# The first stage of a binary convolution with spectral token mixing: two image pairs interleaved chunk by chunk, x kept by fours of tokens, batch norm applied by ScalarE

## What was changed

The order of TensorE's chunks in the first program is a new list, in which chunks of the two pairs alternate, and the lists of ScalarE, VectorE and GpSimd are rewritten to go with it. ScalarE applies scale and bias of the batch norm to each convolution chunk in its PSUM bank, where it had added the bias to all of x; VectorE then adds x in a plain addition and writes the sum in another order, groups of four tokens together, which the later steps read ("x_turned"). The branch matrices are weighed by ScalarE and summed by GpSimd, where VectorE did both in one operation each. The signs of the weights move from ScalarE to VectorE; the folding of one set of squares by GpSimd is gone, so VectorE sums all of them in full. x is loaded in smaller first parts, the small inputs go through ScalarE's queue, and eight matmuls on zeroed data run ahead of the first chunk. In the second program three pairs of buffers lie in x[1], and the output is written to a buffer of its own.

```diff
-FOLDED = 1
...
+X_PARTS = ((1, 1, 2, 3), (4, 3))
 HALF_TOP = 14
+
+WARM_FIRST = 8
...
+def in_groups(x):
+
+    return x[:, 0:TOK].rearrange("p (g b a) -> p g b a", b=NB, a=ACH)
+
+
+def add_tokens(vector, x, q, c, bank):
+    v = in_groups(x[q])[:, c]
+    return vector.tensor_tensor(v, bank[:, 0:ACH * NB].rearrange("p (a b) -> p b a", a=ACH), v, ALU.add)
...
+IMAGE_ORDER = """
+cen 0 0 4; wt 0 0 2; cen 0 5 6; conv 0 0 0; tx 0 0 5; cen 1 0 0; tx 0 6 6; conv 0 1 1; filt 0 0 0;
+tx 0 7 7; cen 1 1 1; conv 0 2 2; cen 1 2 3; filt 0 1 1; cen 1 4 4; conv 0 3 5; cen 1 5 5; conv 0 6 6;
+cen 1 6 6; filt 0 2 3; conv 1 0 0; tr 0 0 0; tx 1 0 3; tr 0 1 2; tx 1 4 6; conv 1 1 1; tx 1 7 7;
+tr 0 3 7; conv 1 2 2; xt 0 0 0; conv 1 3 6; v 0 0 2; tr 1 0 2; xt 0 1 1; tr 1 3 7; v 0 3 3; z 0 0 3;
+xt 0 2 2; z 0 4 6; xt 0 3 4; z 0 7 7; xt 0 5 6; z 1 0 2; xt 0 7 7; z 1 3 7
+"""
+
+
 def image_chunks():
-
-    def all_of(kind, q=0):
-        return [(kind, q, c) for c in range(COUNT[kind])]
-
-    cen, conv = all_of("cen", 0), all_of("conv", 0)
-    order = cen[:4] + all_of("filt") + cen[4:] + all_of("wt") + all_of("tx", 0)
-    order += conv[:4] + all_of("cen", 1) + conv[4:] + all_of("tx", 1) + all_of("tr", 0) + all_of("v")
-    order += all_of("conv", 1) + all_of("tr", 1) + all_of("z", 0)
-    z, turned = all_of("z", 1), all_of("xt", 0)
-    order += turned[0:2]
-    for c in range(NTOK):
-        order += z[c:c + 1] + turned[c + 2:c + 3]
+    order = []
+    for entry in IMAGE_ORDER.split(";"):
+        kind, q, first, last = entry.split()
+        order += [(kind, int(q), c) for c in range(int(first), int(last) + 1)]
...
+        x_turned = [keep["x_turned0"], x[0]]
...
+            def load_x(q, n):
+                part = slice(CW * sum(X_PARTS[q][:n]), CW * sum(X_PARTS[q][:n + 1]))
+                sp.dma_start(x[q][:, part], x_pairs[q][:, part]).then_inc(x_loaded[q][n], 16)
...
-            sp.dma_start(ident_center[:].rearrange("p k n -> p (k n)"), d["c_ident_center"]
-                         ).then_inc(loaded["const"], 16)
-            sp.dma_start(phi_in[:], d["phi"]).then_inc(loaded["phi"], 16)
-            load_x(0, 0)
-            sp.dma_start(mix[:, 0:2 * NBR], d["mix"]).then_inc(loaded["mix"], 16)
-            sp.dma_start(conv_in[:], d["conv"]).then_inc(loaded["conv"], 16)
-            load_x(0, 1)
-            sp.dma_start(s1_in[:], d["c_step1"]).then_inc(loaded["s1"], 16)
-            sp.dma_start(s2_in[:], d["c_step_last"]).then_inc(loaded["s2"], 16)
+            for n in range(len(X_PARTS[0])):
+                load_x(0, n)
+            sp.dma_start(s1_in, d["c_step1"]).then_inc(loaded["s1"], 16)
+            sp.dma_start(s2_in, d["c_step_last"]).then_inc(loaded["s2"], 16)
             sp.dma_start(rows[:], d["c_rows"]).then_inc(loaded["rows"], 16)
-            load_x(1, 0)
-            load_x(1, 1)
+            for n in range(len(X_PARTS[1])):
+                load_x(1, n)
...
-                    mm = nc.tensor.matmul(bank[0:NB, 128 * j:128 * j + 128], x[q][:, ACH * c + j:TOK:NA],
+                    mm = nc.tensor.matmul(bank[0:NB, 128 * j:128 * j + 128], in_groups(x_turned[q])[:, c, :, j],
...
+                pe.wait_ge(normed, c // 2 + 1)
...
+            pe.wait_ge(warm_ready, 1)
+            for _ in range(WARM_FIRST):
+                nc.tensor.matmul(ring_b[:, 3, :], warm[:, 0:128], warm, start=True, stop=True)
...
-            def add_bias(q):
-
-                act.wait_ge(ready["cen"], until("cen", q, NCONV - 1))
+            def scale_and_shift(q, c):
+
                 act.wait_ge(bn_done, 1)
-                nc.scalar.activation(x[q][:], x[q][:], ACT.Identity, bias=bn_out[:, 1:2]).then_inc(biased, 1)
-
-            def weigh_first():
-                act.wait_ge(loaded["m"], 16 * NBR)
-                act.wait_ge(weight_ready, 1)
-                nc.scalar.activation(branch[0], branch[0], ACT.Copy, scale=weight[:, 0:1]).then_inc(first_weighed, 1)
+                act.wait_ge(ready["conv"], until("conv", q, c))
+                bank = bank_of("conv", q, c)[:, 0:CW]
+                nc.scalar.activation(bank, bank, ACT.Identity, bias=bn_out[:, 1:2], scale=bn_out[:, 0:1]
+                                     ).then_inc(shifted, 1)
+
+            def scale_branch(n):
+                if n == 0:
+                    act.wait_ge(loaded["m"], 16 * NBR)
+                    act.wait_ge(weight_ready, 1)
+                nc.scalar.activation(branch[n], branch[n], ACT.Copy, scale=weight[:, n:n + 1]
+                                     ).then_inc(branch_scaled, 1)
...
+            act.dma_start(ident_center[:].rearrange("p k n -> p (k n)"), d["c_ident_center"]).then_inc(loaded["const"], 16)
+            act.dma_start(conv_in[:], d["conv"]).then_inc(loaded["conv"], 16)
+            act.dma_start(mix[:, 0:2 * NBR], d["mix"]).then_inc(loaded["mix"], 16)
+            act.dma_start(phi_in, d["phi"]).then_inc(loaded["phi"], 16)
+            for c in range(0, 2):
                 save_centered(0, c)
+            exponentials()
+            for c in range(2, 4):
+                save_centered(0, c)
             square_root(0, bn[:, 11:12], bn[:, 5:6])
+            for c in range(4, 7):
                 save_centered(0, c)
+            scale_and_shift(0, 0)
+            for c in range(0, 6):
                 save_turned(0, c)
+            squares(0, 0)
+            save_turned(0, 6)
+            scale_and_shift(0, 1)
+            save_turned(0, 7)
+            save_centered(1, 0)
+            squares(0, 1)
+            scale_and_shift(0, 2)
+            for c in range(0, 2):
+                scale_branch(c)
+            scale_and_shift(0, 3)
+            save_centered(1, 1)
+            scale_branch(2)
+            scale_and_shift(0, 4)
+            save_centered(1, 2)
+            scale_and_shift(0, 5)
+            scale_branch(3)
+            token_root(0)
+            save_centered(1, 3)
+            scale_and_shift(0, 6)
+            for c in range(4, 7):
                 save_centered(1, c)
+            scale_and_shift(1, 0)
...
+            def add_branch(n):
+                pool.wait_ge(branch_scaled, n + 1)
+                if n > 1:
+                    pool.wait_ge(weighed, n - 1)
+                nc.gpsimd.tensor_tensor(branch[0], branch[n], branch[0], ALU.add).then_inc(weighed, 1)
+
+            def add_last_branch():
+                pool.wait_ge(branch_scaled, NBR)
+                pool.wait_ge(weighed, NBR - 2)
+                for dst, part in ((chosen, delays), (branch[0], plus_minus)):
+                    nc.gpsimd.tensor_tensor(dst[:, part], branch[NBR - 1][:, part], branch[0][:, part], ALU.add
+                                            ).then_inc(weighed, 1)
...
+            clear_matrices()
+            powers()
+            for c in range(1, 3):
+                add_branch(c)
+            add_last_branch()
+            for c in range(0, 4):
+                scale_by_root(0, c)
...
+            def sign_conv_w(half):
+
+                w = w_raw[half, :].rearrange("o (i t) -> o t i", t=9)
+                link(nc.vector.tensor_scalar(w_diag[half, :, half], w, 0.0, None, ALU.is_lt))
+                nc.vector.scalar_tensor_tensor(w_diag[half, :, half], w, 0.0, w_diag[half, :, half],
+                                               ALU.is_gt, ALU.subtract).then_inc(signed, 1)
...
-            def weigh_matrices():
-
-                dve.wait_ge(weight_ready, 1)
-                dve.wait_ge(first_weighed, 1)
-                for n in range(1, NBR - 1):
-                    link(nc.vector.scalar_tensor_tensor(branch[0], branch[n], weight[:, n:n + 1], branch[0],
-                                                        ALU.mult, ALU.add))
-                for dst, part in ((chosen, delays), (branch[0], plus_minus)):
-                    link(nc.vector.scalar_tensor_tensor(dst[:, part], branch[NBR - 1][:, part], weight[:, NBR - 1:NBR],
-                                                        branch[0][:, part], ALU.mult, ALU.add))
...
                 terms = square[:, 4 * h:4 * h + 4, :].rearrange(groups, n=CH)
-                if n == FOLDED:
-                    dve.wait_ge(folded, h + 1)
-                    terms = terms[:, :, 0:CH // 2]
-                else:
-                    dve.wait_ge(squared, 2 * n + h + 1)
+                dve.wait_ge(squared, 2 * n + h + 1)
                 nc.vector.tensor_reduce(stat[n][:, 0, 32 * h:32 * h + 32], terms, AX, ALU.add).then_inc(summed, 1)
 
...
             def residual(q, c):
-                if c == 0:
-                    dve.wait_ge(biased, q + 1)
-                dve.wait_ge(ready["conv"], until("conv", q, c))
-                v = x[q][:, CW * c:CW * c + CW]
-                nc.vector.scalar_tensor_tensor(v, bank_of("conv", q, c)[:, 0:CW], bn_out[:, 0:1], v,
-                                               ALU.mult, ALU.add).then_inc(saved["conv"], 1)
+                dve.wait_ge(shifted, until("conv", q, c))
```

(166 more changed lines are left out.)

163 lines of the change are left out of this document (66 added, 97 removed).

## What the kernel has to compute

```python
# x: (32, 64, 56, 56)
x = x + _L0_conv_ref(_ln_c(x), ...)         # norm over channels, then:
#   out = conv3x3(sign(x_n), scale * sign(w)); out = batchnorm(out); out + x_n
t = _to_tokens(x)                           # 3136 tokens of 64 channels
t = t + _L0_ffn_ref(_ln_t(t), ...)          # token norm, then:
#   for the branches i = 0..3, with the first T, T/2, T/4, T/8 of the T tokens:
#     s_i = sum_k filter_k (*) u @ M_phi[i, k] + short delays @ M_u[i]   (FFT convolution)
#   weights = straight-through one-hot of softmax(log_weights + gumbel)
#   result = sum_i s_i * weights[i]
x = _from_tokens(t, x)
```

## The kernel as it stood

| what | value |
|---|---|
| median of 3 runs | 318.84 us (318.32 to 320.89) |
| the profiled execution's own time | 321.03 us |
| its span on the slowest core (core 4) | 319.2 us (others 313.2 to 319.2) |
| PE busy over the span | 278.9 us (87%) |
| DVE, ACT, POOL busy | 212.6, 179.8, 94.4 us |
| mean granted TensorE clock, core 4 | 0.966 |

### Profiler output for the unedited kernel

How to read it: one execution, slowest core, us unless ns; L and a number is a source line. 1 busy time by engine, 2 the same in 40 slices (tenths; PEclk the granted TensorE clock), 3 DMA queues, 4 the chain that set the end, 5 groups by cost and what they waited for, 6 DMA issues and landing times.

```text
span 319.2 us, 9579 instructions; the slowest of 8 cores (313.2 to 319.2 us)
## 1 busy us (share of the span) xinstructions
PE 278.9 (87%) x4069; PEld 217.4 (68%) x4069; DVE 212.6 (67%) x340; ACT 179.8 (56%) x291; POOL 94.4 (30%) x83
## 2 busy tenths in 40 slices
PE   0869895995989889799999999999999999993891
PEld 0436464972487449688887887888888888861891
DVE  1793799688767948666776677676776767731361
ACT  0689987354715547776685667766676666800000
POOL 3600092097572514699011110111101110111000
PEclk9999997899699999999999999999999999999699
DMA  7998450004000096522454344543455343343044
GB/s 150 279 330 319 125 147 2 0 5 110 5 2 0 40 378 181 142 88 84 112 137 130 87 123 121 147 119 92 113 134 146 86 104 88 87 134 81 21 201 201
DMA packets 29596, 38.71 MB, mean 121 GB/s; under 512 B 6800, under 2 KB 25842, under 8 KB 29170
## 3 DMA queue, kind: packets, MB, share of 16 engines
q1 hardware_dynamic: 24682, 33.74, 35.1%
q0 software_dynamic: 4320, 3.98, 5.9%
q10 hardware_dynamic: 552, 0.39, 0.4%
HBM read 16.08 MB, written 8.45 MB: 77 GB/s over the span
## 4 chain that ended last, share of the span: by engine, by line
PE 54%; DMA 4%; issue 1%; ACT 1%; DVE 1%; SPq 1%; POOL 0%; DVEq 0%; POOLq 0%
PE ring L1140 19%; PE mixed L1160 19%; PE x_bank L1134 5%; PE ring L1208 5%; PE ring L1177 4%; DMA w_in<-wf 3%; DMA xn<-xn 1%; PE ring L1195 1%; SPq L1046 1%; ACT hf L1302 0%; ACT packed L1302 0%; DVE xn L1276 0%; POOL w_in L1051 0%; DVE xs L1248 0%; ACT xs L1302 0%
## 5 line engine op out<-in xcount | busy, mean ns | idle before, releaser
L1284 DVE COPY hf<-ring 128x512 f32<-128x512 f32 x125 | 80.5, 684 | 34.3 <-PE ring L1140 34.2
L1302 ACT ACTIVATE hf<-ring 128x512 f32<-128x512 f32 x131 | 71.3, 595 | 50.0 <-PE ring L1140 49.8
L1140 PE MATMUL ring<-v_mov,m_sta 128*128 128x128 f16 x1024 | 69.0, 219 | 1.4 <-PEq L256 1.4
L1160 PE MATMUL mixed<-hf,xs 128*32 128x128 f32 x2046 | 68.7, 276 | 0.0
L1140 PEld LDWEIGHTS ring<-v_mov,m_sta 128*128 128x128 f16 x1024 | 59.1, 98 | 11.4 <-DVE hf L1284 5.8
L1160 PEld LDWEIGHTS mixed<-hf,xs 128*32 128x32 f32 x2046 | 52.1, 109 | 6.7 <-issue 0.6
L1051 POOL DMA_DIRECT2D w_in<-wf x30 | 20.9, 700 | 118.2 <-DVE wf L1298 104.4
L1302 ACT ACTIVATE xs<-x_bank 64x256 f32<-64x256 f32 x62 | 37.7, 608 | 1.8 <-PE x_bank L1134 0.7
L465 PE MATMUL ring_b<-signs_padded,conv_w 128*128 128x448 bf16 x126 | 27.6, 381 | 5.4 <-DVE x L846 5.4
L1276 DVE COPY xn<-mixed 128x512 f32<-128x512 f32 x32 | 22.1, 692 | 8.4 <-PE mixed L1160 8.4
L475 PE MATMUL ring_b<-ident_center,x 128*98 128x128 f32 x128 | 23.3, 350 | 4.7 <-DVE x L846 4.7
(11 more groups left out here) (126 smaller groups left out, 310.4 us busy)
## 6 DMA issues: line engine op xcount, KB each, us to landing
xn<-xn SPq DMA_DIRECT2D x62, 128.0 KB, 2.9
z_in<-signals_scratch SPq DMA_DIRECT2D x32, 128.0 KB, 4.3
w_in<-wf POOLq DMA_DIRECT2D x30, 128.0 KB, 5.0
out_dram<-x SPq DMA_DIRECT2D x2, 1568.0 KB, 5.3
signals_scratch<-w_in SPq DMA_DIRECT2D x6, 512.0 KB, 3.0
w_in<-in_c_fwd SPq DMA_DIRECT2D x4, 512.0 KB, 14.8
fwd<-in_c_both SPq DMA_DIRECT2D x16, 128.0 KB, 4.3
x<-in_x SPq DMA_DIRECT2D x2, 896.0 KB, 9.4
```

Source lines behind the costliest of these rows:

```text
L1140: mm = nc.tensor.matmul(bank[:, 128 * i:128 * i + 128], m_sta[:, 4 * k + i, :], v_mov[:, 2 * UF * u:2 * UF * u + 2 * UF], start=True, stop ...
L1160: mm = nc.tensor.matmul(out[32 * j:32 * j + 32, s], sta, hf[u % 2][:, f], start=(h == 0), stop=(h == HALVES - 1), tile_position=(0, 32 * j))
L1284: copy(hf[u % 2][:, :, :, 4 * k:4 * k + 4], bank.rearrange("p (e r f) -> p f r e", r=2, f=UF)).then_inc(saved[name], 1)
L1302: saver(act, "act", lambda dst, src: nc.scalar.activation(dst, src, ACT.Copy))
```

## Measured

New time over old: 0.988, so faster.

| | before | changed |
|---|---|---|
| median time | 319.78 us (4 runs, 318.32 to 320.89) | 315.56 us (4 runs, 314.9 to 317.15) |
| ratio to before | | 0.988, 95% interval 0.984 to 0.992 |
| median span of the 8 cores, profiled execution | 316.5 us | 311.6 us |

The kernel is faster by 1.2%; I had forecast 305 us, with a range of 297 to 312.

The account below looks back on a forecast made before the run. The prediction took TensorE, late to start and stopped by VectorE, as the longest engine of the first program, the only part shortened. Its terms, 4 + 2 + 7 + 2 - 2 + 1 = 14 us, gave 305 us, range 297 to 312.

Parts of the forecast that it names:

- the earlier start: Start of the first program: smaller first load of x and small inputs on another queue start TensorE some 4 us earlier.
- the warm matmuls: First centring chunks: eight matmuls ahead bring their pace (5.47 us for 8) nearer to later ones, about 2 us.
- the faster turn: Turn in the first program: reading x at a stride of four elements, not 32, may speed weight loads, 1 to 2 us.
- Nothing later is shortened: After the first program, which ends at the second's first matmul at 119.46 us: the change shortens nothing there.
- Two stops of TensorE filled with chunks of the other pair: First program, ahead of one turn and within the second convolution: stops of 3.83 and 4.01 us filled, about 7 us gained.
- New waits between fixed lists: First program: the four engines' fixed lists make new waits, about 2 us taken off the gain.
- the strongest way to the other side: First program: lists don't mesh, GpSimd's additions delay and slow VectorE; two or three new 5 us stops, 321 us in all.
- Clock lost around the stops: First program, around TensorE's two stops for VectorE: clock lost there is about 2 us, counted as gain.

## Looking back

### Why the prediction was right in direction and wrong in size

Forecast: 305 us, 297 to 312. Measured: 315.56 us, a ratio of 0.988 (0.984 to 0.992). The direction was right, and I gave 0.93 to "faster by over 1%", which the interval of 0.8 to 1.6% doesn't quite settle. The size was three times too large. The forecast added up to 14 us; the first program's own work gave 9.5, and 4.9 of these were lost again behind it. Of the 14, three terms came to little: the earlier start (about 1 us for 4), the warm matmuls (nothing for 2) and the faster turn (nothing for 1).

**The main cause.** The interleaved lists cut the first program by 9.5 us (its last matmul ends at 106.0 us and not 115.5, median of the cores), and half of that is lost again between it and the second program: 6.8 us are left at the second's first matmul and 4.6 at its first signal matmul, the first one that needs what the stores wrote. The time fell by 4.2 us. The loss has two halves. TensorE waits 4.07 us at the barrier where it had waited 1.41. SyncE issues eight stores there, six of 512 KB and two of 128 KB, and with the closing chunks 0.86 us apart, where most had been 1.22, each of the last five takes 1.2 us to issue, where all had taken 0.30 to 0.35; the last is out 3.6 us behind TensorE's last matmul. And behind that wait the granted clock is 0.50 from 110 to 115 us, so the way to the first signal matmul takes 9.1 us where it took 6.9. With TensorE kept busy through the wait by 18 matmuls that compute nothing, the clock stayed at 1.00, the first signal matmul came 2.4 us earlier and the kernel took 313.86 us beside 315.61. With three of the stores issued by ScalarE the wait was 2.01 us and the kernel took 313.67 us. The two edits weren't tried together, so how much of the 4.9 us both would bring back isn't shown.

The Trainium skill's page "TensorE: Matmul & The Clock Gate", section "What's actually happening", puts it as "the default state is throttled, and activity releases the throttle". By that rule the trace agrees: 0.50 behind a wait of 4.07 us, and 1.00 when the wait was filled.

**"Nothing later is shortened": the step that failed.** The prediction ended the first program at the second's first matmul and carried its whole gain through the barrier and to the end of the kernel; that something at the handover could grow was put at nothing, without a reason. It grew by 2.7 us of wait and 2.2 us of slower matmuls, 4.9 us in all. The profile before already showed 1.41 us at the barrier; I didn't ask what else had to finish there, or how fast it could go. From the first signal matmul on the kernels take the same time: the stretch to the last stage took 169.9 us before and 169.2 us after.

**An earlier start, 4 us: it happened and bought about 1.** The first centring moved from 9.5 to 4.6 us. But VectorE, which makes the signs of the weights that the convolution needs, began that work at 10.0 us against 9.8 before (medians), since its first input lands no sooner, and the following parts of x made TensorE stop 2.5 us more on core 0. With the loads at the start put back nearly as they were the first program ended 1.2 to 1.4 us later, little more than such medians vary from run to run, and the kernel took 316.2 us, a ratio of 0.986 (0.980 to 0.992) to the kernel before, beside 0.988 with the new loads: the start is no measurable part of the gain.

**Eight warm matmuls ahead of the first chunk, 2 us: no.** Behind them the second pair of centring records took 0.99 us (1.83 without them on six of eight cores), but pauses of 0.91 and 1.58 us for x stand around it; the next six records took 4.03 us, 0.67 us each, with the granted clock at 0.50 from 10 to 12 us. That is the pace that the first eight had before (5.47 us), beside a granted clock of 1.00, so the clock rows don't explain that pace. Without them the kernel took 316.14 us, a ratio of 0.987 (0.981 to 0.993).

**Two stops of TensorE filled with chunks of the other pair, 7 us: right.** TensorE's waits for VectorE from the first turn to the end of the first program were 10.1 us as the median of the cores (two of about 4 us on core 4 and several small ones) and are 3.6 us now. That is a gain of 6.5 us with the new waits already taken off, where 7 less 2 had been forecast. The first turn itself starts 3.6 us earlier, and 2.6 us earlier even with the old loads, since the preparation of filters and signs no longer stands ahead of it. Together these are the 9.5 us, within 0.6.

**New waits between fixed lists, 2 us: right kind, larger.** One stop of 2.82 us is new, and the clock is 0.83 from 40 to 50 us behind it. It comes from the strongest way to the other side that the prediction named, GpSimd's additions slowing VectorE: a comparison of four columns took 2.38 us beside them and 0.23 without, and two operations 3.53 and 1.28. With the additions left out the stop was gone and the kernel took 314.18 us, 1.4 us less than with them, so this rival was true and worth little; the wait for GpSimd's reduction over partitions stood behind it. A small operation on 98x64 that had taken 5.56 us in the kernel before, and that the prediction counted as VectorE's own work, ended with a row of GpSimd operations (63.3 to 74.7 us); the same one took 0.18 us in the changed kernel, with GpSimd idle.

The Trainium skill's page "SBUF — State Buffer", section "SBUF: two separate sides", says that VectorE and GpSimd take one pair of ports by an exclusive lock for a whole instruction, when VectorE's operation uses it. The trace agrees for the two lines above (2.38 and 3.53 us beside GpSimd); the sum of squares, with one tensor as its input, took 2.28 us at 71.4 us, where GpSimd was at work from 70.0 to 75.6 us, and 2.28 us at 59.9 us, where it was idle.

**A faster turn back over the tokens, 1 to 2 us: no.** At a stride of four elements a weight load took 276 ns on average (64 of them, 75 to 90 us), against 263 ns at a stride of 32 in the kernel before; a matmul record took 7.47 us for 40, 187 ns, against 11.11 us for 64, 174 ns.

**Clock lost around the stops, 2 us: regained there, spent again.** Summed over ten-microsecond windows of core 0 up to 100 us, length times what the granted clock is short of 1.00, it was 5.1 us before (0.83, 0.83, 0.85 and 0.98 in four of them) and is 3.4 us now (0.97, 0.86, 0.83); but 0.50 over the five microseconds behind the barrier is another 2.5 us.

### What to carry to other kernels

When a program ends in a barrier, the sum doesn't end with its busiest engine: list what every queue still has to issue there, and how close together those issues will come, before a gain is counted. A wait of some microseconds on TensorE is worth filling with idle matmuls if the clock behind it is seen to fall, as here, where it paid 1.75 us. An earlier first load helped little here, as the second engine's first input came no earlier. And before a milestone is read to a microsecond, compare it between kernels that are alike up to that point: here it moved by up to 1.2 us.

### What I had not expected of the hardware

- A DMA issue isn't of fixed cost. A store took 0.30 to 0.35 us to issue when stores came about 1.2 us apart, and 1.19 to 1.22 us from the fourth of eight on when they came closer, of 512 KB or of 128 KB alike. The DMA engines moved up to some 400 GB/s in both kernels. On a second queue three of the same stores took 0.34, 0.34 and 0.56 us, so what held them belongs to the one queue; which limit of it that is, no run shows.
- GpSimd's reduction over partitions shows 0.37 us of busy time, but stood 5.7 us behind the end of its neighbour on that engine, and 7.05 us with the additions left out; VectorE had its result at 56.8 and 56.9 us. Why it comes no earlier was not settled.
- A weight load in f32 gains nothing from a stride of 16 bytes over one of 128 bytes: 276 and 263 ns.
